# Normalising the first pair of mixing weights ahead of the weighted stacks, in place of the second pair behind them

## The edit

The factor of the norm is put on the first weights (0:2) and no longer on the second (2:4). VectorE therefore waits for GpSimd's power, and scales, ahead of the four multiplies that write `qw` and `kw`, and lets the scaling settle. The wait for `mix_ready` further down falls away. The scaling has the same shape as before.

```diff
@@ -1135,6 +1135,10 @@
                 stack_heads(1)
                 if b:
                     residual_first(b - 1)
+                dve.wait_ge(norm_out, b + 1)
+                st.tell(dve.tensor_tensor(flat[:, :, 0:2], flat[:, :, 0:2], spread(ms, 3, N0), ALU.mult),
+                        mix_ready, b + 1)
+                st.settle()
                 for tt in range(TT):
                     q, k = heads(qk[:, tt, 0]), heads(qk[:, tt, 1])
                     st(dve.tensor_tensor(qw[:, tt].rearrange("p i (n h) -> p i n h", h=HD0), spread(q, 1, 2),
@@ -1142,9 +1146,6 @@
                     st.tell(dve.tensor_tensor(kw[:, tt].rearrange("p i (n h) -> p i n h", h=HD0), spread(k, 1, 2),
                                               spread(mixw[:, tt, 1, 0:2], 3, HD0), ALU.mult),
                             stacked, b * 4 + tt + 3)
-                dve.wait_ge(norm_out, b + 1)
-                st.tell(dve.tensor_tensor(flat[:, :, 2:4], flat[:, :, 2:4], spread(ms, 3, N0), ALU.mult),
-                        mix_ready, b + 1)
                 for at, u in enumerate(TURNED_DVE):
                     dve.wait_ge(projected, b * PROJ0 + 8 + u)
                     st.tell(dve.tensor_copy(turned(u), turned_bank(u)), evac_d, b * EVD0 + 4 + at)
@@ -1154,7 +1155,6 @@
                         st.tell(ins, values_ready, b + 1)
                     else:
                         st(ins)
-                dve.wait_ge(mix_ready, b + 1)
                 for i, part in enumerate((fold, fold_tmp)):
                     st(dve.tensor_tensor(part, spread(mixw[:, :, 3, i], 3, N0), spread(mixw[:, :, 3, 2 + i], 2, N0), ALU.mult))
                 dve.wait_ge(projected, b * PROJ0 + 18)
```

## The program it belongs to

```python
def _rmsnorm_noscale(x, eps=1e-06):
    var = jnp.mean(x * x, axis=-1, keepdims=True)
    return x * jax.lax.rsqrt(var + eps)

def _cross_head_proj(inputs, qw1, qw2, kw1, kw2, qdd, kdd):
    h_q = jnp.einsum('bnts,btin->btsi', inputs, qw1)
    out = inputs + jnp.einsum('btsi,btin->bnts', h_q, qw2)
    h_k = jnp.einsum('bnts,bsin->btsi', inputs, kw1)
    out = out + jnp.einsum('btsi,bsin->bnts', h_k, kw2)
    ...
```

## Where the time went without the edit

| what | value |
| --- | --- |
| time, median of 3 runs | 1072.09 us (1070.98 to 1073.14) |
| the profiled execution's own time | 1072.09 us |
| its span in the trace | 1070.3 us |
| PE busy | 924.9 us (86%) |
| DVE busy | 790.1 us (74%) |
| ACT busy | 574.1 us (54%) |
| POOL busy | 187.3 us (17%) |
| mean granted TensorE clock | 0.952 |
| chain that ended last, by engine | PE 42%, DVE 29%, ACT 13%, issue 7%, DMA 5% |
| chain, third batch: L1857 transposes (x40) | 256.98 us to 261.46 us, followed at once by L1785 |
| L542, the power on GpSimd (x4) | 2928/3209/3215 ns (least, median, most) |
| L1146, the scaling of the second weights (x4) | 418 ns each |

### One profiled run, no edit

The page is one execution under the profiler, slowest core; times in us unless marked ns, Lnnn a source line. Parts: engine busy times, 40 slices in busy tenths (PEclk is TensorE's granted clock), DMA queues, the critical chain, the costliest instruction groups (busy, mean ns, idle before and its releaser), DMA issues.

```text
span 1070.3 us, 18270 instructions
## 1 busy us (share of the span) xinstructions
PE 924.9 (86%) x6216; PEld 666.3 (62%) x6216; DVE 790.1 (74%) x2089; ACT 574.1 (54%) x1458; POOL 187.3 (17%) x168
## 2 busy tenths in 40 slices
PE   2889898989798979869999999878988997899993
PEld 2767686778677867654466766633333337688983
DVE  7678888889888988896359999457676676365654
ACT  2688557874887478714133333045665771455551
POOL 1101020021102110224724444200000005011111
PEclk9999998999999999979999999969999997799997
DMA  9999940000000000023358775604645653788773
GB/s 244 199 211 238 239 114 1 2 1 1 1 2 1 1 1 2 1 87 114 140 163 251 239 242 176 236 1 157 237 157 180 215 197 129 277 307 308 274 276 128
DMA packets 71453, 153.81 MB, mean 144 GB/s; under 512 B 11439, under 2 KB 53054, under 8 KB 67136
## 3 DMA queue, kind: packets, MB, share of 16 engines
q1 hardware_dynamic: 65696, 139.93, 43.5%
q0 software_dynamic: 5664, 12.71, 3.2%
HBM read 122.09 MB, written 62.19 MB: 172 GB/s over the span
## 4 chain that ended last, share of the span: by engine, by line
PE 42%; DVE 29%; ACT 13%; issue 7%; DMA 5%; POOL 1%; SPq 1%; DVEq 0%; ACTq 0%; POOLq 0%
PE ps L1785 37%; DVE arena L1200 3%; DVE arena L1217 3%; ACT arena L657 3%; ACT arena L686 3%; DVE arena L1535 2%; DVE arena L1174 2%; DMA arena<-split 2%; ACT arena L693 2%; DMA arena<-slots 1%; ACT arena L679 1%; POOL slots L580 1%; ACT arena L677 1%; PE ps L1857 1%; DVE den L1033 1%
## 5 line engine op out<-in xcount | busy, mean ns | idle before, releaser
L1785 PE MATMUL ps<-arena 128*128 128x128 f32 (+16 forms) x4652 | 725.7, 331 | 61.5 <-ACT arena L657 30.9
L1785 PEld LDWEIGHTS ps<-arena 128*128 128x128 f32 (+7 forms) x4652 | 496.8, 149 | 220.5 <-issue 87.6
L1535 DVE TENSOR_REDUCE arena<-ps 128x4 f16<-128x1024 f32 (+1 forms) x48 | 58.8, 1227 | 49.8 <-PE ps L1785 49.7
L1191 DVE SCALAR_TENSOR_TENSOR arena<-arena,ps 128x128 f32<-128x128 f32 (+1 forms) x128 | 47.2, 411 | 56.2 <-PE ps L1785 30.3
L1217 DVE SCALAR_TENSOR_TENSOR arena<-arena 128x128 f32<-128x128 f32 x240 | 84.0, 411 | 0.5
L657 ACT ACTIVATE arena<-ident,arena 128x128 f32<-128x128 f32 x256 | 80.7, 393 | 0.0
L1762 DVE CAST arena<-arena 128x128 f16<-128x128 f32 (+1 forms) x128 | 33.4, 261 | 62.9 <-ACT arena L912 60.4
L912 ACT ACTIVATE arena<-ps,arena 128x128 f32<-128x128 f32 (+1 forms) x128 | 50.0, 416 | 43.8 <-PE ps L1785 38.8
L817 ACT ACTIVATE arena<-ps 128x1024 f32<-128x1024 f32 x48 | 49.1, 1024 | 42.9 <-PE ps L1785 42.9
L560 POOL DMA_INDIRECT made<-arena x47 | 53.0, 1129 | 86.3 <-DVE arena L1448 84.8
L528 POOL TENSOR_TENSOR den<-den,backd 128x512 f32<-128x512 f32 x8 | 10.5, 1308 | 285.0 <-DVE euv L1014 285.0
(11 more groups left out here) (301 smaller groups left out, 1232.5 us busy)
## 6 DMA issues: line engine op xcount, KB each, us to landing
arena<-split SPq DMA_DIRECT2D x15, 2048.0 KB
arena<-in_w0all SPq DMA_DIRECT2D x32, 608.0 KB, 4.8
slots<-in_blank SPq DMA_DIRECT2D x17, 1040.0 KB, 18.9
arena<-in_w1all SPq DMA_DIRECT2D x16, 1024.0 KB, 6.8
split<-arena SPq DMA_DIRECT2D x32, 512.0 KB, 3.6
slots<-in_blank SPq DMA_DIRECT2D x10, 1044.0 KB, 23.0
arena<-slots SPq DMA_DIRECT2D x47, 130.0 KB, 3.2
side<-made SPq DMA_DIRECT2D x8, 512.0 KB, 6.0
```

The source lines that it names most:

```text
L1535: dve.tensor_reduce(out, ps[:, at:at + 2].rearrange("p j (r s) -> p j r s", r=nr), X, ALU.max, negate=True).then_inc(max1_done, 1)
L1785: return pe.matmul(o, l, r, start=start, stop=stop, skip_group_check=shared)
```

## Forecast, written ahead of the run

The prediction took the late multiplies before TensorE's transposes at the first attention's four batch heads to bound the kernel: 2.2 + 0.7 + 0.6 + 0.6 = 4.1 us, so 1072.1 becomes 1076.2 us, range 1073.8 to 1078.2.

## Measured

The edit cost 0.58% of the run time.

The kernel after took 1080.72 us (median of 22 runs, 1073.39 to 1089.43); in the same series the kernel before took 1074.52 us (22 runs, 1070.06 to 1082.96). The ratio is 1.0058, with a 95% interval of 1.0032 to 1.0084: slower by 3.4 to 9.0 us. The profiled execution of after spans 1076.7 us against 1070.3 us.

The account below looks back on a forecast made before the run.

Parts of the forecast that it names:

- What bounds the heads: Head of each first-attention batch: TensorE's transposes need the last of four vector multiplies, so a late multiply moves everything behind.
- The sum of the four delays: First multiply of the weighted stacks, batch by batch: 2.2 + 0.7 + 0.6 + 0.6 = 4.1 us later.
- The guess that 0.1 us would hide in the back-to-back transposes: Third batch's head, fourth alike: TensorE ran transposes back to back, perhaps hiding 0.1 us of the 0.7 us delay.
- The settled scaling: Ahead of the four multiplies: scaling with its drain takes 0.47 us, estimated from the 0.42 us operation.
- Nothing absorbs it: After the first attention: nothing before the next stage absorbs the delay; its DMA starts only when the attention frees its space.
- The base: Whole kernel before the change: 1072.1 us, to which the delays of 4.1 us were added.
- The range: Whole kernel after the change: 1073.8 to 1078.2 us around the expected 1076.2 us.

## Review

### Why the direction was right and the number missed

The main cause of the slower kernel is the delay at the head of each of the four batches: the first multiply of the weighted stacks has to wait for GpSimd's power, and then for a scaling that must be finished. To the first softmax step this costs 2.06 us in the first batch and 0.66 us in each of the three others, 4.0 us in all; near 430 us, at the end of the first attention, the same matmul is 4.0 us late. By the medians of 22 runs each the kernel is 6.2 us slower (1080.72 against 1074.52 us).

- **What bounds the heads.** The prediction said that the transposes of the weighted stacks wait for the multiplies and that the chain runs on from there. Right, with next to no slack: in the first batch of before TensorE's own earlier transposes ended at 37.89 us and the last multiply at 37.82 us, and just these 0.07 us of the delay vanished there (2.13 us at the first multiply, 2.06 us at the first softmax step). With only the wait for the power moved ahead, the heads grew by 1.60 and three times 0.20 us. With the power on GpSimd replaced by a reciprocal on VectorE they grew by 0.62 to 0.70 us each. So in the first batch the wait for GpSimd is the greater part, in the later ones the scaling on the path is.
- **The sum of the four delays.** It had 2.2 + 0.7 + 0.6 + 0.6 = 4.1 us; measured were 2.06, 0.66, 0.66 and 0.66 us. The guess that 0.1 us would hide in the back-to-back transposes of the third and fourth batch was not borne out beyond 0.04 us.
- **The settled scaling.** It was put at 0.47 us from start to the next start. It measured 0.46 us (34.95 to 35.41 us in the kernel without the power, 37.07 to 37.53 us in the changed one), where behind the multiplies, in the kernel before, the same operation held VectorE for 0.34 us (37.73 to 38.07 us). The heads say the same: 2.06 us with the wait and the scaling in front, 1.60 us with the wait alone. The Trainium skill, "VectorE: DVE Perf Modes", section "The DRAIN you can't avoid", reports for eight tensor copies that a semaphore after each of them adds nothing. Here a tensor_tensor ahead of a wait on its own result cost 0.12 us more, so for this operation the measurement decides.
- **Nothing absorbs it.** Right. With the change in the first batch only, its 2.06 us were still there (2.1 us) near 430 us: the heads of the second, third and fourth batch came 1.4, 2.0 and 2.3 us late. The changed kernel itself was 4.0 us late at the same place. Behind the attention single profiles of one kernel drift apart by more than this, so nothing finer is shown there.
- **The base, the first step that failed.** The prediction added 4.1 us to 1072.09 us, the median of three runs, and gave 1073.8 to 1078.2 us. In 22 runs the kernel before has a median of 1074.52 us and reaches from 1070.06 to 1082.96 us. That base is 2.4 us of the 4.5 us by which the forecast of 1076.2 missed 1080.72 us. With it the forecast would have been 1078.6 us. Two further series gave the unchanged kernel medians of 1076.32 (29 runs) and 1075.35 us (17 runs), so three runs were too few to fix the base.
- **The range, the second step that failed.** It reached 2.0 us above its centre, where single runs of the unchanged kernel lie up to 8.4 us above their own median, and it held no term for that. The other 2.1 us of the miss are the difference between 4.1 us and the 6.2 us between the two medians. The ratio's interval, 3.4 to 9.0 us, holds 4.1 us. A second series of the same two kernels gave 1.0034 (1.0007 to 1.0062), that is 0.8 to 6.7 us. Taking all runs whose clock is listed, 35 of after have a mean of 1080.94 us and 48 of before 1076.46 us: 4.5 us more, give or take 1.8; with the other runs of before from the first series it is 4.8 us, give or take 1.7. Fitting one straight line of time against mean clock to all kernels' runs, which takes out much of the spread, gives 5.1 us, give or take 0.9, which just leaves 4.1 us out. The same fit gives 2.6 us, give or take 1.5, for the wait alone moved (its heads: 2.2 us) and 2.3 us, give or take 1.5, for the change in the first batch only (2.1 us), but 5.4 us, give or take 1.5, for the reciprocal in place of the power, whose heads explain 2.7. So the forecast's size is borne out to about a microsecond. What the possible remaining microsecond is, no run settles.
- **The pair of profiles misleads.** Their spans differ by 6.4 us, but 3.7 us of the gap open between 820 and 892 us of the span, where the trace of after is at the lower clock and the first trace of before isn't. The unchanged kernel before, profiled once more, was at the lower clock in the same place and lost the same 3.7 us. The changed kernel, profiled once more, lost nothing there.
- **A term put at nothing: the clock behind the new idle.** The prediction made no allowance for TensorE's clock. In one of two profiles of the changed kernel the clock dropped to 1.2 GHz behind the new idle of 1.79 us in the first batch and cost 3.2 us; in the other, and in that of the kernel changed in its first batch only, it stayed at 2.4 GHz. With the wait made 6 us longer in each batch, the drops came in every batch and added 10.3 us to the 27.9 us of plain delay. A cost that comes in some executions only may be part of the unsettled microsecond, but three profiles can't show how often it comes. The Trainium skill, "TensorE: Matmul & The Clock Gate", section "What's actually happening", says that the gate watches activity on a schedule of its own, which doesn't start with the kernel, so that the point of a transition differs between runs. The two profiles of the changed kernel agree that the point differs (granted clock 0.57 and 1.00 from 41 to 49 us); why it does, they don't show. Nor is an idle the only thing that goes with a lower clock: with the power replaced by a reciprocal and no idle of VectorE left, the mean granted clock from 30 to 430 us was 0.94, against 0.97 in the kernel before, and that kernel was 9.1 us late near 430 us where its heads explain 2.7.

### What to carry to other kernels

A factor that may stand on either of two operands belongs on the one that is needed later: the result of a slow side engine is free only as long as nobody on the chain wants it, and an operation of 0.42 us that costs nothing behind the chain's work costs its full 0.46 us ahead of it. Add up such delays head by head from the timeline; they held here to 0.1 us. Give the total a range by the kernel's own run-to-run spread, which was 16 us over 29 runs of the kernel before, and look at the granted clock before putting a gap between two single profiles down to a change.

### What the runs showed of the hardware

- Durations and distances at one clock level repeat almost exactly: over two profiles of each kernel the heads' distances to the first multiply agreed within 0.01 us. The whole time doesn't: 1068.62 to 1084.29 us for the same kernel in one series. Over all runs a lower mean granted clock by 0.01 went with about 6.6 us more.
- Stretches at 1.2 GHz come at the same places of the program in some executions and not in others; in the one profile with idles of 6.2 to 7.7 us at the heads, TensorE was at the lower level behind each of the four, and behind an idle of 1.79 us in one execution of three.
- GpSimd's power over 128x16 numbers took 2.93 to 3.21 us, and 2.89 us when one followed another; a reciprocal of the same shape on VectorE took 0.25 us.
